# A decoder's mixture-of-experts stage: token rows transposed by block-dealt DMA and VectorE instead of TensorE, and the experts' weight conversion dealt over two tiles

### Which function is being tuned?

```python
x = x + attn(layernorm(x))
x = x + xattn(layernorm(x), ctx)
xf = layernorm(x).reshape(2048, 512)
gates = softmax(xf @ router_w.T)                  # 8 experts, top 2 kept and normalised
for wg_e, wu_e, wd_e, g_e in experts:             # hidden width 352
    routed += (silu(xf @ wg_e) * (xf @ wu_e)) @ wd_e * g_e
shared = (silu(xf @ sg) * (xf @ su)) @ sd         # hidden width 704, done as two halves of 352
return x + routed + shared
```

### Which lines change?

TensorE's `turn_rows` is gone. The rows are loaded "dealt": a DMA places the four 32-row groups of a tile and its four 128-column quarters so that one VectorE 32x32 block transpose of 128x512 gives the transposed tile. For the shared expert, the normalised rows are first stored to DRAM (`xn4_dram`) in that order; for routed tiles four DMAs of 64 KB with 512-byte pieces take the place of one DMA of 2 KB rows. VectorE does the block transpose (`x_turn`) between `hid_low` and `hidden`; `rows` is free for the next load after it. The order of the contracted index is changed to suit, on the host, in the gate and up weights, whose load has four rows of 2.8 KB a partition in place of one of 11.3 KB. The weights' conversion on ScalarE moves behind the silu, the copy of the rows and the store of a routed tile, with two pieces in the second unit of an expert and two in the third.

```diff
+            def load_group(eng, n, a):
+                eng.dma_start(rows[32 * a:32 * a + 32, :].rearrange("p (g c) -> p g c", g=G),
+                              sorted_dram[bass.ds((n - TT) * P, P), a * P:(a + 1) * P].rearrange("(g j) c -> j g c", g=G)
+                              ).then_inc(rows_loaded, 16)
...
-            def load_rows(n, src):
-                hold(sp, x_product, n)
-                sp.dma_start(rows[:], src).then_inc(rows_loaded, 16)
+            def store_rows(b):
+                sp.wait_ge(norm4_ready, QT * (b + 1))
+                for g in range(G):
+                    sp.dma_start(xn4_dram[QT * b:QT * (b + 1), :, :, g, :].rearrange("t a j c -> j t a c"),
+                                 xn4[32 * g:32 * g + 32, QT * b:QT * (b + 1), :].rearrange("j t (a c) -> j t a c", a=G)
+                                 ).then_inc(xn4_stored, 16)
+            def load_dealt(n, t):
+                hold(sp, x_turned, n)
+                sp.sem_inc(rows_loading, 1)
+                sp.dma_start(rows[:], xn4_dram[bass.ds(t, 1)].rearrange("t a j g c -> (t a j) (g c)")).then_inc(rows_loaded, 16 * G)
+            def load_sorted(n):
+                sp.wait_ge(x_turned, n)
+                sp.sem_inc(rows_loading, 1)
+                for a in range(G):
+                    load_group(sp, n, a)
...
             def load_expert(pos):
-                pool.dma_start(ew_raw[:, 0:KD * 2 * EH], gate_up_w[pos]).then_inc(ew_loaded, 16)
+                pool.dma_start(ew_raw[:, 0:KD * 2 * EH].rearrange("p (k c) -> p k c", k=KD), gate_up_w[pos].rearrange("k p c -> p k c")
+                               ).then_inc(ew_loaded, 16)
...
             def x_part(n):                                   # ScalarE
-                act.wait_ge(x_product, n + 1)
-                copy(xT[:, 0], bank[4][:].rearrange("p (k c) -> p k c", k=KD)).then_inc(x_high, 1)
+                act.wait_ge(x_turned, n + 1)
+                copy(xT[:, 0].rearrange("p k (g j) -> p k g j", g=G),
+                     bank[4][:].rearrange("p (g k j) -> p k g j", g=G, k=KD)).then_inc(x_high, 1)
...
                 hid_part(n - 1)                              # unit, ScalarE
-                if split is not None:
-                    act.wait_ge(y_ready, n - 1)
-                    expert_high(split, PIECES[:3])
                 silu(n)
                 if more:
                     x_part(n + 1)
                 if last_stage == "routed":
                     take_routed(n - 1)
                 if split is not None:
-                    expert_high(split, PIECES[3:])
+                    act.wait_ge(y_ready, n - 1)
+                    expert_high(split, PIECES[:2])
+                if rest is not None:
+                    expert_high(rest, PIECES[2:])
...
+            def x_turn(n):                                   # VectorE
+                dve.wait_ge(rows_loaded, 16 * G * n + 16 * G)
+                hold(dve, x_split, n)
+                dve.transpose(bank[4][:].rearrange("p (b j) -> p b j", j=32),
+                              rows[:].rearrange("p (b i) -> p b i", i=32)).then_inc(x_turned, 1)
...
                 hid_low(n - 1)                               # unit, VectorE
+                if more:
+                    x_turn(n + 1)
                 hidden(n)
...
                 gate_up(n, slot)                             # unit, TensorE
-                if more:
-                    turn_rows(n + 1)
                 down(n - 1, last_slot)
...
-        "gate_up_w": gu.reshape(NE, KD, P, 2 * EH).transpose(0, 2, 1, 3).reshape(NE, P, KD * 2 * EH),
+        "gate_up_w": gu.reshape(NE, G, KD, 32, 2 * EH).transpose(0, 2, 1, 3, 4).reshape(NE, KD, P, 2 * EH),
```

More of the change, by code:

```diff
@@ L71, in decoder_kernel @@
     inv_dram = nc.dram_tensor("inverse_sums", [2, P * QT], F32, kind="Internal").ap()
+    xn4_dram = nc.dram_tensor("ffn_rows", [TT, G, 32, G, P], F32, kind="Internal").ap()
     cq_dram = nc.dram_tensor("cq_latents", [B, 2 * KQ, P, S], F32, kind="Internal").ap()
@@ L142, in decoder_kernel @@
         xn4 = sb("xn4", [P, TT, D], F32, late)
+        rows = sb("rows", [P, D], F32, late)
+        xT = sb("xT", [P, 2, KD, P], F32R, late)
         xT4 = sb("xT4", [P, QT, KD, P], F32, late)
-        sb("spare", [P, 2048], F32, late)
+        sb("spare", [P, 512], F32, late)
         ctx_raw = sb("ctx_raw", [P, 2, KC, S], F32, late)
@@ L158, in decoder_kernel @@
         last = ExitStack()
-        last.enter_context(nc.sbuf_tensor("xn4_kept", [P, TT, D], F32))
+        last.enter_context(nc.sbuf_tensor("kept", [P, TT * D + D + 2 * KD * P], F32))
+        picked = sb("picked", [P, 2, 2, D], F32, last)
         silu_g = sb("silu_g", [P, EH], F32, last)
@@ L162, in decoder_kernel @@
         y_out = sb("y_out", [P, D], F32, last)
-        xT = sb("xT", [P, 2, KD, P], F32R, last)
-        rows = sb("rows", [P, D], F32, last)
         (logit, gate, pick, pick0, pick1, expert_no, tile_floor, rank, sum_a,
@@ L169, in decoder_kernel @@
         hidT = sb("hidT", [P, 2, KH, P], F32R, last)
-        picked = sb("picked", [P, 2, 2, D], F32, last)
         grid_i = sb("grid_i", [P, 2, TT, E], I32, last)
@@ L283, in decoder_kernel @@
         ew_split = sem("ew_split")
+        xn4_stored = sem("xn4_stored")
+        rows_loading = sem("rows_loading")
         rows_loaded = sem("rows_loaded")
-        x_product, x_high, x_split = trio("x")
+        x_turned = sem("x_turned")
+        x_high = sem("x_high")
+        x_split = sem("x_split")
         gu_ready = sem("gu_ready")
@@ L522, in units @@
                 unit(n, 0, 0, "shared", n, "shared", n - 1, split=1 if n == ROUTER_STEPS else None)
-            with eng.Fori(ROUTER_STEPS + 1, TT) as n:
+            unit(ROUTER_STEPS + 1, 0, 0, "shared", ROUTER_STEPS + 1, "shared", ROUTER_STEPS, rest=1)
+            with eng.Fori(ROUTER_STEPS + 2, TT) as n:
                 unit(n, 0, 0, "shared", n, "shared", n - 1)
@@ L531, in expert @@
                 unit(start + 1, (e + 1) % 2, (e + 1) % 2, "routed", None, "routed", None, split=e + 2)
-                with eng.Fori(start + 2, stop) as n:
+                unit(start + 2, (e + 1) % 2, (e + 1) % 2, "routed", None, "routed", None, rest=e + 2)
+                with eng.Fori(start + 3, stop) as n:
                     unit(n, (e + 1) % 2, (e + 1) % 2, "routed", None, "routed", None)
@@ L630, in _ @@
                 load_ctx(b)
-            def load_rows(n, src):
-                hold(sp, x_product, n)
-                sp.dma_start(rows[:], src).then_inc(rows_loaded, 16)
[L637 to L641, removed]
+            def store_rows(b):
[13 more added lines that the diff above has]
+                    load_group(sp, n, a)
+            store_rows(0)
+            sp.wait_ge(xn4_stored, 16 * G)
+            load_dealt(0, 0)
+            for b in range(1, B):
+                store_rows(b)
+            sp.wait_ge(xn4_stored, 16 * G * B)
             with sp.Fori(1, TT) as n:
-                load_rows(n, xn4[:, bass.ds(n, 1), :].rearrange("p o d -> p (o d)"))
+                load_dealt(n, n)
             sp.wait_ge(slots_ready, 1)
@@ L646, in _ @@
             stop = first_unit(sp, E)
-            load_rows(TT, sorted_dram[0:P, :])
+            load_sorted(TT)
             with sp.Fori(TT + 1, stop) as n:
-                load_rows(n, sorted_rows(n))
-            load_rows(stop, xn4[:, 0, :])
+                load_sorted(n)
+            load_dealt(stop, 0)
             with sp.Fori(1, TT) as t:
-                load_rows(stop + t, xn4[:, bass.ds(t, 1), :].rearrange("p o d -> p (o d)"))
+                load_dealt(stop + t, t)
             sp.wait_ge(stored, 16 * TT)
@@ L968, in begin, with unit @@
                 x_part(1)
-            def unit(n, slot, last_slot, stage, tile, last_stage, last_tile, opens=None, split=None, more=True):
+            def unit(n, slot, last_slot, stage, tile, last_stage, last_tile, opens=None, split=None, rest=None, more=True):
                 hid_part(n - 1)
-                if split is not None:
-                    act.wait_ge(y_ready, n - 1)
-                    expert_high(split, PIECES[:3])
                 silu(n)
@@ L1301, in place_tokens @@
                 dve.tensor_copy(choice_row[:], choice_slot[:]).then_inc(slots_ready, 1)
+            def x_turn(n):
[3 more added lines that the diff above has]
+                              rows[:].rearrange("p (b i) -> p b i", i=32)).then_inc(x_turned, 1)
             def x_low(n):
                 dve.wait_ge(x_high, n + 1)
-                low(xT[:, 1], bank[4][:].rearrange("p (k c) -> p k c", k=KD), xT[:, 0]).then_inc(x_split, 1)
+                dve.tensor_tensor(xT[:, 1].rearrange("p k (g j) -> p k g j", g=G),
+                                  bank[4][:].rearrange("p (g k j) -> p k g j", g=G, k=KD),
+                                  f32(xT[:, 0]).rearrange("p k (g j) -> p k g j", g=G), ALU.subtract).then_inc(x_split, 1)
             def hidden(n):
@@ L1332, in begin @@
             def begin():
```

(7 more changed lines are left out.)

### What did one profiled run look like?

The page is one execution under the profiler, slowest core; times in us unless marked ns, Lnnn a source line. Parts: engine busy times, 40 slices in busy tenths (PEclk is TensorE's granted clock), DMA queues, the critical chain, the costliest instruction groups (busy, mean ns, idle before and its releaser), DMA issues.

```text
span 1497.8 us, 23973 instructions
## 1 busy us (share of the span) xinstructions
PE 1383.3 (92%) x6678; PEld 1143.0 (76%) x6679; DVE 898.0 (60%) x1633; ACT 667.9 (45%) x1426; POOL 746.8 (50%) x792
## 2 busy tenths in 40 slices
PE   4978989999999998999999887889999999999996
PEld 3755768778677776867777566788998888889995
DVE  5636767777676776767787657656333333323554
ACT  2335555465554655546556334423224444444221
POOL 1116768777776877868787611030722223322432
PEclk9999999999999999999999989979999999999998
DMA  4237867867677677776774300031623343442543
GB/s 172 101 119 232 236 195 229 233 196 227 205 217 231 202 224 208 219 229 204 216 204 133 85 14 1 1 130 52 237 106 121 135 135 128 168 160 71 168 154 105
DMA packets 120607, 239.76 MB, mean 160 GB/s; under 512 B 33041, under 2 KB 33041, under 8 KB 119154
## 3 DMA queue, kind: packets, MB, share of 16 engines
q1 hardware_dynamic: 72674, 105.34, 22.9%
q0 software_dynamic: 30272, 106.59, 22.7%
q10 hardware_dynamic: 17616, 27.28, 6.0%
HBM read 120.49 MB, written 43.12 MB: 109 GB/s over the span
## 4 chain that ended last, share of the span: by engine, by line
PE 33%; DVE 5%; ACT 5%; DMA 4%; issue 3%; POOL 2%; ACTq 1%; DVEq 0%; POOLq 0%; SPq 0%
PE bank L302 10%; PE bank L304 9%; PE bank L303 9%; DMA rows<-sorted_rows 3%; PE bank L1565 2%; ACT ew L801 1%; PE bank L1582 1%; PE bank L1533 1%; DMA picked<-sorted_rows,choice_row 1%; POOL pT L689 1%; ACT probs L912 1%; DVE stats L1001 1%; DVE xn L1014 1%; PE bank L1549 1%; ACT pT L801 1%
## 5 line engine op out<-in xcount | busy, mean ns | idle before, releaser
L689 POOL TENSOR_TENSOR pT<-block_t,pT 128x512 fp32r<-128x512 f32 x256 | 328.2, 1293 | 120.9 <-ACT pT L801 120.2
L855 ACT ACTIVATE probs<-bank,negmax 128x512 f32<-128x512 f32 x256 | 176.1, 688 | 322.2 <-DVE negmax L1099 271.2
L1087 DVE STREAM_TRANSPOSE block_t<-regroup 128x512 f32<-128x512 f32 x256 | 178.7, 698 | 34.8 <-DMA regroup<-probs 34.8
L302 PE MATMUL bank<-ew,xT 128*128 128x352 f32 (+1 forms) x544 | 182.2, 335 | 1.8 <-DVE xT L1029 1.5
L1099 DVE TENSOR_REDUCE negmax<-bank 128x1 f32<-128x512 f32 x256 | 173.3, 677 | 7.6 <-PE bank L304 6.9
L304 PE MATMUL bank<-ew,xT 128*128 128x352 f32 (+1 forms) x544 | 176.5, 324 | 0.0
L303 PE MATMUL bank<-ew,xT 128*128 128x352 f32 (+1 forms) x544 | 176.1, 324 | 0.0
L750 POOL TENSOR_TENSOR ew<-ew_raw,ew 128x1408 f32 (+5 forms) x29 | 65.4, 2279 | 191.5 <-ACT ew L801 191.5
L801 ACT ACTIVATE pT<-block_t 128x512 fp32r<-128x512 f32 x256 | 158.6, 621 | 0.9 <-DVE block_t L1087 0.7
L493 POOL DMA_DIRECT2D regroup<-probs x256 | 127.3, 504 | 29.8 <-ACT probs L855 25.4
L302 PE MATMUL bank<-ckvT,qT 128*128 128x512 f32 x256 | 107.7, 421 | 33.4 <-ACT probs L855 22.0
(11 more groups left out here) (205 smaller groups left out, 3191.3 us busy)
## 6 DMA issues: line engine op xcount, KB each, us to landing
cqT<-cq_latents POOLq DMA_DIRECT2D x30, 1536.0 KB, 9.5
regroup<-probs SPq DMA_DIRECT2D x512, 64.0 KB, 3.1
regroup<-probs ACTq DMA_DIRECT2D x256, 64.0 KB, 3.1
regroup<-probs POOLq DMA_DIRECT2D x256, 64.0 KB, 2.7
inv_row<-inverse_sums SPq DMA_DIRECT2D x64, 256.0 KB, 3.9
sorted_rows<-zero_rows SPq DMA_DIRECT2D x56, 256.0 KB, 4.2
ew_raw<-gate_up_w POOLq DMA_DIRECT2D x10, 1408.0 KB, 6.1
rows<-sorted_rows SPq DMA_DIRECT2D x36, 256.0 KB, 2.7
```

What stands on the lines that cost most here:

```text
L302: pe.matmul(acc, lhs[1], rhs[0], start=first, stop=False)
L689: pool.tensor_tensor(pT[:, 1, j, :], block_t[:, j], f32(pT[:, 0, j, :]), ALU.subtract).then_inc(pt_low, 1)
L855: act.activation(probs[:, (u + 1) % 2, :, s, :], bank[s % 2][:].rearrange("p (a k) -> p a k", a=G), ACT.Exp, bias=negmax[:, n % 8:n % 8 + ...
L1087: dve.transpose(block_t[:, j].rearrange("p (b r) -> p b r", r=32), regroup[:, w % 2].rearrange("p g t (j k) -> p (g t) j k", j=QT)[:, :, j ...
```

### How fast was the old version?

| what | value |
|---|---|
| time, median of three runs | 1500.4 us |
| the profiled execution: its own time, its span | 1499.45 us, 1497.8 us |
| TensorE busy in the whole span | 1383.3 us (92%) |
| TensorE busy at 1100 to 1140, and at 1400 to 1450 us | 40.0 of 40, 50.0 of 50 us |
| granted TensorE clock from 1100 to 1450 us | 1.00 |
| ScalarE: silu, and copy of the turned rows, one of each | 0.46 and 0.60 us |
| VectorE: low part of the turned rows; 128x512 block transpose (elsewhere in the kernel) | 0.69; 0.70 us |
| TensorE: starts of two neighbouring gate or up products | 0.16 us apart |
| `rows<-sorted_rows` (256 KB, 2 KB a row), median from issue to landing | 2.7 us |
| `regroup<-probs` (64 KB, 512 bytes a row), issued by SyncE | 3.1 us |

### What happened to the run time?

New time over old: 1.0059, so slower.

The changed kernel takes 1506.95 us (median of 13 runs, 1501.7 to 1509.6) beside 1497.92 us for the kernel before on the same chips (13 runs): a ratio of 1.0059, with a 95% interval of 1.0043 to 1.0076. It is 9 us slower, where 14 to 16 us less was forecast. The profiled execution took 1509.34 us, its span is 1507.7 us.

A forecast was written before the change was run, and what follows sets the result against it. TensorE was taken as the bound in the expert units. From 1500 us: minus 33 transposes, plus 14 handovers, 3 hidden copies, 4 late rows, minus 2 earlier start, about 1486; predicted 1484 us, range 1468 to 1498.

The forecast's parts named there:

- TensorE is the bound and loses 0.48 us a unit: Expert units: row transposes hold TensorE 0.48 us of a 6.69 us unit; without them a unit takes about 6.2 us.
- the work in place of it hides: Expert units: silu, copy and low part fit beside TensorE's 2.4 us; the 0.70 us block transpose fits on VectorE before that.
- The 0.48 us multiplied by all 68 units: All expert units: removing the row transposes from each of 68 units saves 33 us.
- The handover of four-tile experts: Where experts change: TensorE waits about 3.4 us for GpSimd's low parts; four handovers cost 14 us, five-tile experts none.
- Copies of the hidden rows that wait behind ScalarE's conversion: Split units: two conversion pieces behind the silu delay the hidden copies, perhaps 3 us more over all experts.
- Late rows: Routed row loads: 512-byte pieces beside the weights' load add 4 us to 4.3 us in seven earlier waits.
- strongest counter-case: Routed units: four row DMAs set a 7.5 us loop, costing 29 us, about 1525 us in all; chance of slower 0.07.
- An earlier start of the first unit: Start of the expert units: the first unit beginning sooner may give back 2 us.

### Why was the prediction wrong?

**The main cause.** Taking the transposes off TensorE does make a unit 0.47 us shorter, but where experts change TensorE now waits for something else, and behind the longer of these waits its clock falls to half. So the kernel became 9 us slower (ratio 1.0059) where 14 to 16 us less was forecast. With the conversion of the weights moved behind the silu and over two units, TensorE waits for GpSimd's low parts: 14.1 us at the four changes that follow an expert of four tiles, and then up to 18 products at half clock. The move alone, made in the kernel before, where no shorter unit gives anything back, cost 27 us (ratio 1.0178). With the move undone in the changed kernel it is the rows, in 512-byte pieces beside the next weights' load: 30.9 us of waits of VectorE, and the ratio is still 1.0032. Only with the move undone and one of two things more does the gain come through: with the rows loaded in 2 KB rows (not dealt, so a measure and not a solution) the kernel took 1474.24 beside 1495.75 us, ratio 0.9863, and with the later weights' loads cut to 16 of 128 partitions the ratio was 0.9885.

**TensorE is the bound and loses 0.48 us a unit, and the work in place of it hides: right where nothing else ended last.** Plain shared units went from 6.70 to 6.23 us.

**The 0.48 us multiplied by all 68 units, 33 us: wrong for the last 13 of them.** The prediction took the last half for bound by TensorE, since TensorE was busy for all of 1400 to 1450 us. GpSimd's loop of two gathers, their landing and a store took 5.9 to 6.9 us a tile before (6.4 in the mean), hidden by the unit of 6.70 us, and 6.7 to 7.3 us after, longer than a unit of 6.23 us. So units 54 to 67 went from 88.3 to 89.8 us in place of about 82. With the wait for the landing taken out of GpSimd's loop they took 82.1 us, and the kernel 1499.87 us (ratio 1.0008 to the kernel before, in place of 1.0059): a loss of 7.7 us that the sum did not have.

**The handover of four-tile experts (TensorE waits for GpSimd's low parts of the next weights), 3.4 us each, 14 us: right as a wait (14.1 us in four), but wrong as the whole price.** The missing term is the clock. After the first wait of 3.53 us the granted clock was 0.50 for 5.5 us, and 18 products started 0.29 us apart in place of 0.16; after the others 10, 17 and 10 did. With TensorE kept occupied by idle transposes through the waits, the clock stayed at 1.00 and the four units fell from 48.7 to 41.0 us together. In the changed kernel these four units cost 23.7 us over the plain pace, not 14.

**Copies of the hidden rows that wait behind ScalarE's conversion, 3 us more: mis-sized.** The conversion behind the silu made the second unit after the one that begins a conversion (the split unit) start its silu 7.36 to 7.49 us after the one before: eight times about 1.2 us over the 6.23, 9.8 us; the units between lost another 2.9 us (seven times some 0.4). In the kernel before, the units that convert weights cost about 0.8 to 1.0 us each beside late rows, 6 us in all, so that some 6 to 7 us were added.

**Late rows, 4 us on top of the 4.3 us of waits before: too much here, and far too little once the handover wait is gone.** In three five-tile experts the unit behind a late load took 7.7 to 8.3 us, 5 us over the plain pace together, about what the seven waits had cost before. In four-tile experts no such unit appeared: the weights' load was issued 0.4 us after TensorE had resumed (1250.47 beside 1250.07 us), and the unit behind it was stretched by the half clock. With TensorE kept occupied and the clock at 1.00, VectorE did wait 1.0 to 1.1 us for rows in each of these four. The full price of the pieces showed only with the conversion back in its old place, when the first unit of seven experts took 10.1 to 11.1 us, 31 us over the plain pace. The prediction's strongest counter-case named the row loads, but as a loop that sets every routed unit at 7.5 us; the plain routed unit stayed at 6.23 us, and the lateness was confined to the time of the weights' load.

**An earlier start of the first unit, 2 us back: not seen.** The first silu began at 1014.1 us beside 1014.4, and between profiles of kernels with the same start that moment varied from 1006.1 to 1014.1 us.

Of the forecast against the profiles: 9.9 us slower is -0.3 at the start, -5.4 in units 0 to 18, +14.1 in units 18 to 54 and +1.5 in units 54 to 67. In the routed stretch, 36 units at 6.235 us would be 224.5 us; of the 42.2 us above that, the four handovers hold 23.7 us (14.1 of them the wait), the units behind the split 9.8, late rows 5.1, and the rest is small. Most of the 24 us between the forecast and this profile lies in the last half (7.7) and in the handovers beyond their 14 us (9.7); the hidden copies add about 3.5, while the late rows took about 3 less than forecast. The first half gave 5.4 us of a forecast 8.6; some 2 us of that may be scatter, as unit 4 took 8.5 to 10.1 us in profiles of kernels that are alike up to there.

What stays open: the run with 2 KB rows has one DMA where the changed kernel has four, so the size of the pieces and the number of DMAs were not parted; 2 KB rows with the moved conversion in place were not tried; and whether the shorter weight rows (2.8 KB in place of 11.3 KB) help or hurt the rows beside them was not tried by itself.

### What carries over to other kernels?

Work taken from the bounding engine is worth its time only in the units where that engine still ends last: for each stage, look for the loop that comes next (here a gather loop of 5.9 to 6.9 us under a unit of 6.70 us) before multiplying by the number of units. A wait newly put on TensorE costs more than its length, as the products behind it can run at half clock, as they did here; price both. And where data is rearranged by a DMA in small pieces, look at what else is moving at that moment, not at the landing time of an undisturbed load.

### What did the runs show of the hardware?

With the weights' conversion in its old place, and beside a load of about 2 MB of weights, a 256 KB load in 512-byte pieces kept its reader waiting for up to 4.5 us (30.9 us in 13 waits), the same bytes by one DMA in 2 KB rows for up to 2.1 us (7.1 us in 6); without most of the weights' load the pieces were not waited for at all. The Trainium skill says in DMA: Bandwidth & Descriptors (Issuing engines are not separate DMA queues) that transfers issued from different engines run on the same 16 DMA engines and interleave; the runs agree, as rows whose loads SyncE issued waited 30.9 us beside weights whose load GpSimd issued.

The clock fell not only behind the 3.53 us wait: with the conversion back in its old place, waits of 1.96 and 0.47 us of TensorE were followed, some 0.7 us after it had resumed its products, by 3 us at a granted clock of 0.50; waits and slow products together made a unit of 10.7 us out of one of 6.23. Behind the waits of 0.7 to 1.3 and 0.3 us at the late rows of the changed kernel the clock stayed at 1.00. Float32 transposes of the identity, with nobody to read them, were enough to hold the clock at 1.00 through what had been idle waits of 3.5 us.
